# Row sums on VectorE, strips that carry an image bit, and linear units in 32x32 tiles

## What was changed

Strips are ordered anew, so that a 64-row part holds an image bit next to the column position at every level. The normed input is written once more spaced, 24 columns in every 32, into a tile whose rest GpSimd has set to zero (PADDED); 96 products with 64 columns of it as weights turn it, in place of 192 with 32. The gates no longer need to be copied to other partitions: the products that spread them and ScalarE's copy are gone. The linear units read the spaced tile in 32x32 tiles, each one place earlier among the convolutions. VectorE sums the rows of the third level by two reductions, and one product of 132 columns adds up over partitions; the products by Wh start before it. The 5x5 band matrices are stored for each channel in both 64-row parts, so their load doubles from 1280 to 2560 KB.

```diff
-TW_AT = [0, KS[0] * CP * 64, KS[0] * CP * 64 + KS[1] * KB * 64]
+TW_AT = [0, KS[0] * CP * 64, (KS[0] + KS[1]) * CP * 64]
...
-        P0T, P1T = big(TB), big(TB)
+        P0T, P1T = TW[:, 0:TB], big(TB)
+        PADDED = C3
...
-        LINEAR = {(1, 0): ("q", 0), (1, 1): ("global", 0), (2, 0): ("q", 1), (2, 1): ("global", 1)}
+        LINEAR = {(0, 1): ("q", 0), (1, 0): ("q", 1), (1, 1): ("global", 0), (2, 0): ("global", 1)}
...
+        def padded(rows, j, a):
+
+            return PADDED.rearrange("p (b y j x) -> p b j y x", b=2, y=H, j=2)[rows, j // 2, j % 2, a * H // 2:(a + 1) * H // 2, 0:W]
...
+                if to_padded:
+                    for b in range(2):
+                        js = slice(2 * b, 2 * b + 2)
+                        here = PADDED.rearrange("p (b y j x) -> p b j y x", b=2, y=H, j=2)[:, b, :, a * H // 2:(a + 1) * H // 2, 0:W]
+                        last = nc.vector.tensor_tensor(here, halves(dst, a)[:, js].rearrange("p j (y x) -> p j y x", x=W),
+                                                       quad(a)[:, js].rearrange("p j (y x) -> p j y x", x=W), ALU.mult)
+                    last.then_inc(ln_out, 1)
+                    continue
...
-            nc.gpsimd.memset(XNW[:, N:N + 8], 0.0).then_inc(tail_zero, 1)
+            nc.gpsimd.memset(PADDED, 0.0).then_inc(pads_zero, 1)
...
-            act.wait_ge(rep_mm, 1)
-            nc.scalar.activation(GA.rearrange("p (l j c) -> p j l c", l=2, j=2),
-                                 PS[:, 4:6, 0:2 * COLS].rearrange("p j (l c) -> p j l c", l=2), ACT.Copy).then_inc(ga_set, 1)
...
-            for kh in range(2):
-                act.wait_ge(sum_mm, kh + 1)
-                nc.scalar.activation(GG[:, 64 * kh:64 * (kh + 1)], PS[:, 4 * kh, 0:64], ACT.Gelu, scale=1.0 / L).then_inc(glob_set, 1)
+            act.wait_ge(sum_mm, 1)
+            nc.scalar.activation(GG, PS[:, 7, 320:448], ACT.Gelu, scale=1.0 / L).then_inc(glob_set, 1)
             act.wait_ge(gadd_mm, 1)
-            nc.scalar.activation(GADD, PS[:, 5, 0:J], ACT.Copy).then_inc(gadd_set, 1)
+            nc.scalar.activation(GADD, PS[:, 7, 448:448 + GROUPS], ACT.Copy).then_inc(gadd_set, 1)
...
-                cols = COLS if l == 1 else 2 * COLS
-                g = CT0[:, (CP + 1) * COLS:(CP + 2) * COLS] if l == 1 else GA[:, l // 2 * cols:(l // 2 + 1) * cols]
+                g = CT0[:, (CP + l) * COLS:(CP + l + 1) * COLS]
+                dve.wait_ge(ctx_dve, 3)
                 dve.wait_ge(gelu_set, 2 * (2 * l + kh + 1))
-                if l != 1:
-                    dve.wait_ge(ga_set, 1)
-                n = TB // 2 // cols
-                nc.vector.tensor_tensor(dst[:, half].rearrange("p (n c) -> p n c", c=cols),
-                                        src[:, half].rearrange("p (n c) -> p n c", c=cols),
-                                        g.unsqueeze(1).to_broadcast([128, n, cols]), ALU.mult).then_inc(gated, 1)
+                nc.vector.tensor_tensor(dst[:, half].rearrange("p (n c) -> p n c", c=COLS),
+                                        src[:, half].rearrange("p (n c) -> p n c", c=COLS),
+                                        g.unsqueeze(1).to_broadcast([128, CP // 2, COLS]), ALU.mult).then_inc(gated, 1)
...
+            def sum_rows(kh):
+                dve.wait_ge(gelu_set, 2 * (2 * 2 + kh + 1))
+                nc.vector.tensor_reduce(YS[:, 64 * kh:64 * (kh + 1)],
+                                        C3[:, kh * TB // 2:(kh + 1) * TB // 2].rearrange("p (i y) -> p i y", y=H),
+                                        AX.X, ALU.add).then_inc(summed_c, 1)
+
             for l in range(LEVELS):
                 for kh in range(2):
+                    if l == 2:
+                        sum_rows(kh)
...
-            def ctx_rows(ys):
-                for y in ys:
-                    for j in range(J):
+
+            def ctx_rows(a):
+                for y in range(a * H // 2, (a + 1) * H // 2):
+                    for j1 in range(2):
                         for c0 in range(2):
-                            strip = 2 * (j // 2) + c0
-                            here = PS[C * strip:C * (strip + 1), y // 3, 0:3 * CG * 2 * GROUPS]
-                            here = here.rearrange("p (y c q) -> p y c q", y=3, c=CG)[:, y % 3, :, GROUPS * (j % 2):GROUPS * (j % 2 + 1)]
-                            last = nc.tensor.matmul(here, XNW[:, j * L + y * W:j * L + y * W + 32],
-                                                    fpar("wcg")[:, c0 * CG * GROUPS:(c0 + 1) * CG * GROUPS], start=True, stop=True)
+                            w = fpar("wcg")[:, c0 * CG * GROUPS:(c0 + 1) * CG * GROUPS]
+                            here = PS[64 * c0:64 * (c0 + 1), y // 3, 0:3 * CG * 2 * GROUPS]
+                            here = here.rearrange("p (y c q) -> p y c q", y=3, c=CG)[:, y % 3, :, GROUPS * j1:GROUPS * (j1 + 1)]
+                            at = 64 * (j1 * H + y)
+                            last = nc.tensor.matmul(here, PADDED[:, at:at + 64], w, start=True, stop=True)
                 return last
 
-            pe.wait_ge(ln_out, 1)
-            ctx_rows(range(H // 2 - 1))
-            pe.wait_ge(ln_out, 2)
-            ctx_rows([H // 2 - 1]).then_inc(ctx_mm, 1)
-            ctx_rows(range(H // 2, H)).then_inc(ctx_mm, 1)
-
-            def spread_gates():
-                gates = CT0[:, TB:TB + LEVELS * COLS].rearrange("p (l c) -> p l c", l=LEVELS)[:, 0:LEVELS:2, :]
-                pe.wait_ge(ctx_dve, 3)
-                for r in range(2):
-                    rows = slice(64 * r, 64 * r + 32)
-                    last = nc.tensor.matmul(PS[:, 4 + r, 0:2 * COLS], fpar("rep")[rows, :], gates[rows], start=True, stop=True)
-                last.then_inc(rep_mm, 1)
+            for a in range(2):
+                pe.wait_ge(ln_out, a + 1)
+                ctx_rows(a).then_inc(ctx_mm, 1)
 
             def linear(u, q):
                 kind, a = u
                 w = {"q": fpar("wq"), "global": fpar("wg3")}[kind]
-                for j in range(J):
-                    last = nc.tensor.matmul(PS[:, 4 * q + j, 0:HALF], w, XN[:, j * L + a * HALF:j * L + (a + 1) * HALF],
-                                            start=True, stop=True)
+                last = strips(quad_bank(q), own(w), lambda rows, j: padded(rows, j, a), True, True)
...
-                    if (l, kh) == (0, 1):
-                        pe.wait_ge(ga_set, 1)
-                    if l >= 1 and (l, kh) != (1, 0):
-                        pe.wait_ge(lin_act, 2 * l + kh - 2)
+                    if l >= 1:
+                        pe.wait_ge(lin_act, 2 * (l - 1) + kh + 1)
...
+            def by_j(a, g, src, w, start, stop):
+                for j in range(J):
+                    last = nc.tensor.matmul(PS[C * j:C * (j + 1), 4 * a + g, 0:HALF], fpar(w)[:, C * j:C * (j + 1)],
+                                            turned_row(src, a)[:, g, :, 0:W], start=start, stop=stop, skip_group_check=True)
+                return last
+
+            def modulate(a, g):
+                by_j(a, g, P0T, "wha", True, False)
+                by_j(a, g, P1T, "whb", False, False)
+
+            def finish(a):
+                pe.wait_ge(turned_p, 2 * 2 + a + 1)
+                for g in range(GROUPS):
+                    last = by_j(a, g, P2T, "wha", False, True)
+                last.then_inc(mod_mm, 1)
+
             pe.wait_ge(lin_act, len(LINEARS))
...
-            for kh in range(2):
-                pe.wait_ge(gelu_set, 2 * (2 * 2 + kh + 1))
-                per_row = C3[:, kh * TB // 2:(kh + 1) * TB // 2].rearrange("p (i y) -> p i y", y=H)
-                for y in range(H):
-                    last = nc.tensor.matmul(PS[:, 4 * kh, 0:64], fpar("sumx"), per_row[:, :, y], start=y == 0, stop=y == H - 1)
-                last.then_inc(sum_mm, 1)
...
+            pe.wait_ge(gelu_set, 2 * (2 * 2 + 1))
+            pe.wait_ge(turned_p, 2 * 2)
+            for g in range(GROUPS):
+                modulate(0, g)
+            pe.wait_ge(summed_c, 3)
+            nc.tensor.matmul(PS[:, 7, 320:448 + GROUPS], fpar("sumx"), YS, start=True, stop=True).then_inc(sum_mm, 1)
+            for g in range(GROUPS):
+                if g == GROUPS - 1:
+                    pe.wait_ge(glob_set, 1)
+                modulate(1, g)
+            finish(0)
...
+            for j in range(J):
+                last = nc.tensor.matmul(PS[C * j:C * (j + 1), 7, 448:448 + GROUPS], fpar("whu"),
+                                        GMASK[:, j * GROUPS:(j + 1) * GROUPS], start=False, stop=True, skip_group_check=True)
             last.then_inc(gadd_mm, 1)
             pe.wait_ge(gadd_set, 1)
-            modulate(1)
-            pe.wait_ge(turned_p, 2 * 2 + 2)
-            by_j(1, P2T, "wha", False, True).then_inc(mod_mm, 1)
+            finish(1)
```

(135 more changed lines are left out.)

## What the kernel has to compute

```
y = einsum("bhwc,cd->bhwd", ln(x), Wf) + bf        # 32 -> 32 + 32 + 4
q, ctx, gates = y[..., :32], y[..., 32:64], y[..., 64:]
for l, k in enumerate((k0, k1, k2)):               # 3x3, 5x5, 7x7, one filter per channel
    ctx = gelu(dwconv_same(ctx, k))
    ctx_all += ctx * gates[..., l:l+1]
ctx_all += gelu(mean(ctx, (1, 2))) * gates[..., 3:]
out = layernorm(q * (ctx_all @ Wh + bh)) @ Wp + bp
```

## Where the time went without the edit

| what | value |
|---|---|
| median time, 3 runs | 815.52 us |
| profiled execution: its time / its span | 813.94 us / 812.1 us |
| busy PE / DVE / ACT / POOL | 663.8 / 619.6 / 361.2 / 467.7 us |
| convolution records, up to 160 us | 960, from 35.34 to 82.7 us |
| spreading the gates (L1064), 4 records | 0.91 us |
| transposes L758 of 128x1536, x6 | 17.1 us, 2.87 us each |
| modulator additions L780, four of 128x288 in a row | 1.79 us |
| granted TensorE clock from 40 to 80 us | 1.00 |

### Profiler output for the unedited kernel

The page is one execution under the profiler, slowest core; times in us unless marked ns, Lnnn a source line. Parts: engine busy times, 40 slices in busy tenths (PEclk is TensorE's granted clock), DMA queues, the critical chain, the costliest instruction groups (busy, mean ns, idle before and its releaser), DMA issues. The chain is left out here.

```text
span 812.1 us, 14545 instructions
## 1 busy us (share of the span) xinstructions
PE 663.8 (82%) x5852; PEld 423.8 (52%) x5852; DVE 619.6 (76%) x664; ACT 361.2 (44%) x569; POOL 467.7 (58%) x239
## 2 busy tenths in 40 slices
PE   7699977899583778988888887898888887786696
PEld 4588933566351455554555555555455454452242
DVE  3254256632431999999999999999999999977765
ACT  2032121566337655645655565565565555422000
POOL 0000000000102899999999999999999999970000
PEclk9799688999798799999999999999999999998577
DMA  9300000000025588797887788778779878710001
GB/s 365 148 3 2 1 2 2 2 0 1 3 74 133 154 209 199 200 227 202 201 227 198 203 226 202 201 205 220 208 200 226 200 204 219 201 47 2 1 17 44
DMA packets 35491, 109.22 MB, mean 134 GB/s; under 512 B 6816, under 2 KB 8992, under 8 KB 35040
## 3 DMA queue, kind: packets, MB, share of 16 engines
q1 hardware_dynamic: 35200, 107.40, 50.4%
q0 software_dynamic: 224, 0.90, 0.3%
HBM read 104.73 MB, written 3.54 MB: 133 GB/s over the span
## 5 line engine op out<-in xcount | busy, mean ns | idle before, releaser
L538 POOL TENSOR_TENSOR ring<-ring,big 128x1152 f32<-128x1152 f32 x74 | 193.9, 2634 | 3.6 <-DVE ring L908 3.6
L197 PE MATMUL banks<-ring,main_params 128*128 128x288 f32 x592 | 173.0, 421 | 0.6 <-POOL ring L538 0.6
L685 ACT ACTIVATE big<-big,small 128x576 f32<-128x576 f32 x192 | 142.5, 765 | 30.4 <-DVE ring L908 15.8
L908 DVE TENSOR_TENSOR_SCAN ring<-big,banks 128x576 f32<-128x576 f32 x111 | 146.1, 1339 | 1.9 <-ACT banks L685 0.4
L896 DVE TENSOR_TENSOR banks<-banks,big 128x576 f32<-128x576 f32 x192 | 141.3, 743 | 1.8 <-POOL big L524 1.6
L1262 PE MATMUL banks<-big,selectors 96*128 96x512 bf16 x192 | 72.5, 389 | 70.5 <-DVE ring L908 40.2
L514 POOL COPY big<-normed 128x288 f32<-128x288 f32 x8 | 3.0, 428 | 214.6 <-DVE normed L440 214.6
L197 PEld LDWEIGHTS banks<-ring,main_params 128*128 128x128 f32 x592 | 104.8, 190 | 35.8 <-issue 3.7
L538 POOL TENSOR_TENSOR normed<-normed,big 128x1152 f32<-128x1152 f32 x36 | 94.6, 2637 | 0.2 <-DVE normed L903 0.2
L197 PE MATMUL banks<-normed,main_params 128*128 128x288 f32 x288 | 83.5, 420 | 0.0
L685 ACT ACTIVATE banks<-big,small 128x576 f32<-128x576 f32 x64 | 47.5, 742 | 79.3 <-DVE ring L908 46.3
(11 more groups left out here) (186 smaller groups left out, 1043.0 us busy)
## 6 DMA issues: line engine op xcount, KB each, us to landing
big<-bc_rows SPq DMA_DIRECT2D x256, 288.0 KB, 4.4
big<-bc_rows SPq DMA_DIRECT2D x128, 144.0 KB, 4.5
big<-toeplitz_in SPq DMA_DIRECT2D x1, 3584.0 KB, 21.5
bc_rows<-big SPq DMA_DIRECT2D x16, 144.0 KB, 3.5
big<-toeplitz_in SPq DMA_DIRECT2D x1, 1536.0 KB, 10.4
big<-toeplitz_in SPq DMA_DIRECT2D x1, 1280.0 KB, 12.5
residual<-x_in SPq DMA_DIRECT2D x2, 576.0 KB, 5.9
out<-big SPq DMA_DIRECT2D x16, 72.0 KB, 1.8
```

What stands on the lines that cost most here:

```text
L197: last = nc.tensor.matmul(PS[rows, 2 * p + a, 0:HALF], lhsT, rhs[:, bass.ds(at + a * HALF, HALF)], start=start, stop=stop, skip_group_chec ...
L538: nc.gpsimd.tensor_tensor(slots, slots, CT[k % 5], ALU.mult).then_inc(weighted, 1)
L685: nc.scalar.activation(out, DT[b % 3], ACT.Exp, scale=ANEG[:, s:s + 1]).then_inc(decay_set, 1)
L908: nc.vector.tensor_tensor_scan(slot, DECAY[m % 3], place, 0.0, ALU.mult, ALU.add).then_inc(scanned, 1)
```

## A guess before measuring

TensorE was taken to bound the front, up to about 119 us, then the scans VectorE and GpSimd. Savings of 7 + 1 + 5.6 - 0.5 + 18.5 = 31.6 us, rounded to 30, gave 785 us, range 776 to 795 us.

## Measured

Run time went down by 4.2%.

| | before | after |
|---|---|---|
| median time, 4 runs each | 817.26 us (812.94 to 821.57) | 782.30 us (779.97 to 786.88) |
| ratio, with its 95% interval | | 0.9579 (0.9504 to 0.9654) |
| profiled execution: time / span | 813.94 / 812.1 us | 786.88 / 785.1 us |

What follows compares the result with a forecast made beforehand.

Steps and rivals of the forecast that it cites:

- The tail's size: Tail after the last convolution: 36.5 us before, chained to 18 us with row sums on VectorE, so 18.5 us saved.
- The estimate of 1.7 us for a reduction: Tail: each of VectorE's two row-sum reductions takes about 1.7 us, estimated from its 1536-column product of 1.76 us.
- The turning products: Front of the kernel, 16.1 us: half as many, twice as wide, stream 6.5 to 7.5 us with fewer gaps; 7 us off.
- The linear units and the gates: Among the convolutions: four units in 32x32 tiles save 5.6 us, dropped gate spreading 1 us, ScalarE waits return 0.5 us.
- the gates' 1 us: Products that spread the gates are dropped: 1 us saved.
- A wait on ScalarE: Convolutions: the first linear unit now comes earlier, so waits on ScalarE give back 0.5 us.
- The strongest case against it: Clock stays near half through 45 us of convolutions, costing some 40 us, about 825 us; chance of slower 0.02.
- The prediction's premise: Behind the front, scans hold VectorE and GpSimd untouched, so time saved in front should pass to the end one for one.

## Review

### Why the prediction was right

**The main cause.** The change took the row sums off TensorE, where they lay on the path to the end. Before, 96 records of sums took 18.97 us there, the last 13.8 us of it at half clock, and every later product waited behind them; VectorE does the same in two reductions of 1.75 us, only the second of them after the last gelu, and one product of 0.49 us adds up over partitions. The windows of before over the sums, split where the clock fell:

```profile
82.63:87.80 5.17, 5.17 (x37) 5.17 (x33) 3.45 (x2) 1.51 (x2) 0.00 (x0) 0.99 0.02 3
87.80:101.60 13.80, 13.80 (x70) 13.67 (x72) 1.28 (x1) 0.23 (x1) 0.00 (x0) 0.50 0.00 0
```

Put back on TensorE alone, with all the rest of the change kept, they took 19.37 us, the tail from the last convolution to the second half of the modulated product grew from 17.8 to 39.0 us, and the kernel took 806.49 us in place of 782.30 us (a ratio of 0.9852 against before in place of 0.9579). The tail gave 18.7 of the 34.1 us gained up to the recurrent block.

**The tail's size.** The prediction chained sum, gate, transposes and the two steps of the modulated product to 18 us and took 18.5 us off; measured were 17.8 us and 18.7 us. The estimate of 1.7 us for a reduction, drawn from a product of the same 1536 columns, was 1.75 us. The terms that it named add up to 15.7 us only; the trace shows what the rest stood for: 1.66 us from the last convolution to the second reduction, in which ScalarE finishes the last gelu, and 0.6 us of small steps for the global gate. That the products by Wh now start ahead of the sums is a small part: with only their order put back, the tail ended 3.1 us later and the kernel took 790.07 us.

**The turning products.** The prediction said that half as many products of twice the width stream as long (6.5 to 7.5 us) but need half the instructions, so that most gaps go, and took 7 us off. Measured were 6.7 us of records, one gap of 1.8 us and 7.6 us gained. With 192 narrow products again, in the new places, the turning took 15.4 us in place of 8.5 us and the kernel 793.54 us. The traces show why: TensorE runs through a block of 128 weight loads and 128 matmul records in 2.3 us, but the next block comes 3.7 to 4.0 us after the one ahead in the kernel with 192 products whose large loads were held back (turning 12.1 us), and 3.9 to 6.5 us after it with the loads running. The Trainium skill ("Advanced Engine Details and Errata", ISA Cache) gives a cache line of instructions as 16 KB or 256 instructions; by that rule a gap can stand every 256 instructions, and the traces agree, with 128 weight loads and 128 products between their gaps. During the turning the granted clock fell from 1.00 to 0.50 with gaps of 3.05, 3.50 and 4.16 us marked issue (in three kernels), and stayed at 1.00 over gaps of 1.45 to 2.37 us; this is what these traces show and no rule, for further on the clock stayed at 1.00 over a gap of 3.12 us as well.

**The linear units and the gates.** Their terms, 5.6 + 1 - 0.5 = 6.1 us, measured 5.6 us. With whole-array products put back in the units alone, the stretch of convolutions was 5.5 us longer, 47.16 us in place of 41.66 us; the gates' 1 us hardly shows. A wait on ScalarE was foreseen and is there: the 5x5 level starts 0.43 us late behind the first unit.

**The strongest case against it,** a clock near half through the convolutions, did not come: the granted clock was 1.00 from 27.6 to 69.3 us.

**What the sum left out.** The terms that the prediction added up to 31.6 us measured 7.6 + 5.6 + 18.7 = 31.9 us. Two things stood outside it. First, the layer norm behind the tail: the change also drops `turn=True` in its call, so its centring products went back from 32x32 tiles to whole-array ones, 2.2 us each in place of 0.78 and 1.27 us, which the prediction overlooked. The stretch of the two layer norms still became 2.1 us shorter, 21.26 us at a clock of 1.00 in place of 23.34 us at 0.80 (the window of before stands below); where the clock was 1.00 in both, the trace shows the same 6.12 us:

```profile
119.14:142.48 23.34, 16.23 (x350) 7.92 (x362) 15.43 (x16) 4.25 (x6) 0.00 (x0) 0.80 0.01 2
```

Second, the clock behind the recurrent block's start. In the two profiled executions the stretch from the first statistics of that block to the first scan became 7.1 us longer: 1.5 us ahead of the products that form the inputs of the scans, 2.7 us over the first of these products, 2.9 us behind them. Over those first products the clock was 1.00 before and 0.70 after, for the same products and behind the same gap of 3.1 us.

The windows of before and after, in that order:

```profile
218.40:226.50 8.10, 7.24 (x197) 5.98 (x198) 0.00 (x1) 3.53 (x3) 1.82 (x5) 1.00 0.02 4
```

```profile
185.80:196.60 10.80, 9.93 (x197) 6.65 (x198) 0.02 (x1) 3.51 (x3) 1.83 (x5) 0.70 0.01 3
```

So the spans differ by only 27.0 us, while the medians differ by 35.0 us. The prediction's premise, that time saved in front passes to the end one for one, is borne out from the first scan on (461.5 us of scans before, 462.0 us after), but ahead of it the traced pair loses 7.1 us. Both kernels spread by several us from run to run, and the four runs of after, of 786.88, 784.54, 780.06 and 779.97 us, had a mean clock of 0.948, 0.949, 0.955 and 0.957; the profiled run of after was the slowest of its four, that of before 3.3 us under its median. That it is the clock of this stretch which spreads is read from two traces and was not tested: the traces of the four kernels with one piece of the change put back also took 126.7 to 130.2 us over this stretch, against 120.3 us before and 127.4 us after. Whether the change itself makes a slower clock there likelier stays open; it would have hidden a part of the gain, not made it. That the predicted 785 us lies within 2.7 us of the measured 782.3 us is therefore in part luck: 31.6 us were rounded down to 30 us, the median of before rose from 815.52 to 817.26 us with its fourth run, the layer norms gave 2.1 us that the prediction had not counted, and the run-to-run spread is larger than any of these. What the runs show is the sum up to the end of the tail.

### What to carry to other kernels

Before a chain is shortened, look for work on it that uses its engine badly and that an idle engine can do: 19 us of TensorE became 1.75 us of VectorE on the path, because its other reduction fitted under convolutions still running. Where gaps marked issue stand at every 256 instructions, as here, fewer and larger instructions gain more than their streaming time shows. When two profiles disagree with the medians, mark the same events in both and look at the granted clock of each stretch before a cause is looked for in the code.

### What the runs showed of the hardware that was not expected

TensorE's clock fell while its records showed it at work all the time: with the sums put back on TensorE it was 1.00 before them and 0.50 in the window from 82.0 to 95.5 us, with 13.50 of 13.50 us busy, by weight loads of 128x128 and products of 64 columns; before, the same sums fell to 0.50 as well, from 87.80 us on with 13.80 of 13.80 us busy. The Trainium skill ("TensorE: Matmul & The Clock Gate", Part 1) says that the default is the throttled state and that activity releases it; the trace agrees on the two levels, 0.50 and 1.00, and shows besides that the profile's busy share does not tell which of them is granted.

A block of 256 TensorE instructions took 3.7 to 4.0 us to follow the one ahead even with the DMA engines nearly idle (share 0.01 from 17.9 to 30.0 us, with the large loads held back), though the engine was through it in 2.3 us. And a reduction of 128x1536 in f32 on VectorE took as long, 1.75 us, as a product of two tensors of that size, 1.76 us.
